# Long convolution: two blocks' products written slot-innermost and reduced over neighbouring elements

**Profiler page.** How to read it: one execution, slowest core, us unless ns; L and a number is a source line. 1 busy time by engine, 2 the same in 40 slices (tenths; PEclk the granted TensorE clock), 3 DMA queues, 4 the chain that set the end, 5 groups by cost and what they waited for, 6 DMA issues and landing times. The chain is left out here.

```text
span 1849.9 us, 31170 instructions
## 1 busy us (share of the span) xinstructions
PE 1570.4 (85%) x8720; PEld 1153.6 (62%) x8721; DVE 1251.1 (68%) x2486; ACT 768.3 (42%) x1716; POOL 916.7 (50%) x1061
## 2 busy tenths in 40 slices
PE   4699999999999999999838988989997945999984
PEld 4678887878777878887624544545555935443431
DVE  5588887788877789788649998998896278000000
ACT  3566676666676667577611111111112300322221
POOL 0154444444444444344547878778883000566653
PEclk9799999999999999999979999999997555999997
DMA  4222212222212222211252111112111294344442
GB/s 172 80 83 88 106 56 90 93 94 93 98 56 89 94 95 102 89 69 67 103 185 88 43 50 50 43 43 57 43 48 70 108 314 162 73 74 79 75 74 46
DMA packets 104471, 163.76 MB, mean 89 GB/s; under 512 B 30192, under 2 KB 56816, under 8 KB 104112
## 3 DMA queue, kind: packets, MB, share of 16 engines
q1 hardware_dynamic: 90832, 134.78, 21.6%
q0 software_dynamic: 9376, 19.55, 5.9%
q10 hardware_dynamic: 4160, 8.39, 1.3%
HBM read 125.91 MB, written 35.74 MB: 87 GB/s over the span
## 5 line engine op out<-in xcount | busy, mean ns | idle before, releaser
L1264 PE MATMUL conv_whole<-kv,toep 128*128 128x512 f32 x640 | 353.9, 635 | 47.8 <-DVE prods L1204 47.8
L820 PE MATMUL ring<-xn_hi,win_hi 128*128 128x256 f32 x1088 | 326.3, 300 | 5.1 <-DVE xn_lo L606 2.6
L820 PE MATMUL ring<-xn_lo,win_hi 128*128 128x256 f32 x1088 | 312.2, 287 | 0.0
L820 PE MATMUL ring<-xn_hi,win_lo 128*128 128x256 f32 x1088 | 311.6, 286 | 0.0
L377 POOL TENSOR_TENSOR yz<-ysum,zs 128x256 f32<-128x256 f32 x128 | 120.2, 939 | 309.8 <-DVE ysum L713 309.8
L619 DVE SCALAR_TENSOR_TENSOR xc<-xraw,convw,xc 128x256 f32<-128x256 f32 x384 | 239.0, 687 | 0.0
L820 PEld LDWEIGHTS ring<-xn_hi,win_hi 128*128 128x128 f32 x1088 | 211.8, 195 | 21.3 <-issue 11.8
L1266 PEld LDWEIGHTS conv_half<-kv,toep 128*128 128x128 f32 x640 | 124.2, 194 | 158.2 <-issue 158.2
L820 PEld LDWEIGHTS ring<-xn_lo,win_hi 128*128 128x128 f32 x1088 | 212.6, 195 | 0.7
L820 PEld LDWEIGHTS ring<-xn_hi,win_lo 128*128 128x128 f32 x1088 | 211.5, 194 | 0.0
L487 ACT ACTIVATE mix<-mix,cum_neg 128x256 f32<-128x256 f32 (+1 forms) x512 | 183.9, 442 | 5.7 <-POOL mix L398 5.3
(11 more groups left out here) (248 smaller groups left out, 3352.6 us busy)
## 6 DMA issues: line engine op xcount, KB each, us to landing
mix<-sums SPq DMA_DIRECT2D x64, 768.0 KB, 5.0
xt<-in_x SPq DMA_DIRECT2D x16, 512.0 KB, 3.2
xr<-in_x SPq DMA_DIRECT2D x16, 512.0 KB, 3.3
x<-xr SPq DMA_DIRECT2D x16, 512.0 KB, 2.8
ke<-in_ctx SPq DMA_DIRECT2D x32, 256.0 KB, 3.3
x<-x ACTq DMA_DIRECT2D x4, 2048.0 KB, 20.3
toep<-padded SPq DMA_DIRECT2D x32, 256.0 KB, 3.1
xn<-xn_r SPq DMA_DIRECT2D x32, 256.0 KB, 2.0
```

The lines of the kernel that those rows point to most:

```text
L820: mm = nc.tensor.matmul(out, l[a], r[b], start=i == 0, stop=i == len(pairs) - 1)
L1264: nc.tensor.matmul(yw[lb][:], toep[:, u, (lb - mb) * P:(lb - mb + 1) * P], kv[:, u, mb, 0:WB], start=mb == 0, stop=mb == lb)
```

**Old kernel.**

| what | before |
|---|---|
| time, median of 3 runs | 1855.04 us |
| the profiled execution: its time / its span | 1851.85 us / 1849.9 us |
| TensorE busy, share of the span | 1570.4 us, 85% |
| VectorE busy | 1251.1 us, 68% |
| GpSimd busy | 916.7 us, 50% |
| first, second, third product of a block (L1204, L1209, L1214), mean | 281, 678, 544 ns |
| stretch 1000 to 1180 us, inside the convolution: TensorE / VectorE / GpSimd busy | 159.17 / 162.00 / 143.63 us |
| the same stretch: granted TensorE clock | 0.97 |

**Computes.**

```python
kv = jnp.einsum('bhil,bhjl->bijhl', k_, v_)          # k and v are both ctx
y = irfft(rfft(kv, 2 * L) * rfft(ssm_kernel, 2 * L))[..., :L]
out = y + kv * D[None, None, None, :, None]
out = jnp.einsum('bijhl,bhil->bjhl', out, q_)         # q is the normalised x
x = x + out
```

**Patch.** Blocks 1 and 3 get a tile of their own, woven, of 176 positions with 8 slots each, the slot innermost. Their products have the same operands as before, but neighbouring results now go to addresses 8 elements (32 bytes) apart. The third product of slots 5 to 7 runs past the 128th position into 48 positions more instead of into slots of its own, so one tensor_reduce over 8 neighbouring slots writes 176 sums, and a new tensor_tensor adds the 48 of the overhang to the first 48. Blocks 0 and 2 keep their layout, in a prods of half the size.

```diff
-        prods = sb("prods", [P, KD, RSUM * GB])
-        ot = sb("ot", [P, 2, KD, GB])
+        prods = sb("prods", [P, KD // 2, RSUM * GB])
+        SLOTS_W = SHIFTS + BACK
+        OB = GB + BACK * BATCH
+        woven = sb("woven", [P, KD // 2, OB, SLOTS_W])
+        ot = sb("ot", [P, 2, KD, OB])
...
-                    r0 = prods[:, lb, 0:1]
+                    on_pool = lb in POOL_SUMS
+                    r0 = prods[:, lb // 2, 0:1] if on_pool else woven[:, lb // 2, 0, 0:1]
+                    slot, item = (GB, 1) if on_pool else (1, SLOTS_W)
...
-                    nc.vector.tensor_tensor(prods[:, lb, WB:WB + GB].rearrange("p (s g) -> p s g", s=2),
+                    nc.vector.tensor_tensor(over(r0, WHOLE * slot, [part_r, [HB * item, 2], [item, HB]]),
...
-                    nc.vector.tensor_tensor(prods[:, lb, 0:WB].rearrange("p (s g) -> p s g", s=WHOLE),
+                    nc.vector.tensor_tensor(over(r0, 0, [part_r, [slot, WHOLE], [item, GB]]),
...
-                    nc.vector.tensor_tensor(over(r0, SHIFTS * GB + BATCH, [part_r, [2 * GB + BATCH, BACK], [1, GB]]),
+                    nc.vector.tensor_tensor(over(r0, SHIFTS * slot + BATCH * item,
+                                                 [part_r, [(2 * GB if on_pool else 1) + BATCH * item, BACK], [item, GB]]),
...
-                        nc.vector.tensor_reduce(ot[:, u, lb, :], over(r0, 0, [part_r, [1, GB], [GB, RSUM]]), AX.X,
+                        nc.vector.tensor_reduce(ot[:, u, lb, :], woven[:, lb // 2], AX.X, ALU.add).then_inc(sum_ext, 1)
+                        dve.wait_ge(sum_ext, len(DVE_SUMS) * h + DVE_SUMS.index(lb) + 1)
+                        nc.vector.tensor_tensor(ot[:, u, lb, 0:BACK * BATCH], ot[:, u, lb, 0:BACK * BATCH], ot[:, u, lb, GB:OB],
                                                 ALU.add).then_inc(sum_dve, 1)
```

More of the change, by code:

```diff
@@ L1054, in long_conv @@
         prod = sem("prod")
-        sum_dve, sum_pool = sem("sum_dve"), sem("sum_pool")
+        sum_dve, sum_ext, sum_pool = sem("sum_dve"), sem("sum_ext"), sem("sum_pool")
         o_turned = sem("o_turned")
@@ L1107, in sums @@
                 at = POOL_SUMS.index(lb)
-                r = lambda a, b: prods[:, lb, a * GB:b * GB]
+                r = lambda a, b: prods[:, at, a * GB:b * GB]
                 pool.wait_ge(prod, PRODS * (KD * h + lb + 1))
@@ L1117, in sums @@
                 wait_for(pool, o_turned, h - 1)
-                nc.gpsimd.tensor_tensor(ot[:, u, lb, :], r(0, 1), r(1, 2), ALU.add).then_inc(sum_pool, 1)
+                nc.gpsimd.tensor_tensor(ot[:, u, lb, 0:GB], r(0, 1), r(1, 2), ALU.add).then_inc(sum_pool, 1)
             def body(h, u, it, first, last):
@@ L1160, in _ @@
             nc.vector.memset(prods[:], 0.0).then_inc(cleared, 1)
-            dve.wait_ge(cleared, 1)
+            nc.vector.memset(woven[:], 0.0).then_inc(cleared, 1)
+            dve.wait_ge(cleared, 2)
             def norm(g):
@@ L1250, in turn_o @@
                 for lb in range(KD):
-                    mm = nc.tensor.transpose(op[:, lb * P:(lb + 1) * P], ot[:, u, lb, :], ident[:])
+                    mm = nc.tensor.transpose(op[:, lb * P:(lb + 1) * P], ot[:, u, lb, 0:GB], ident[:])
                 mm.then_inc(o_turned, 1)
```

**After the run.** The kernel now needs 1.6% more time.

The changed kernel takes 1883.82 us (median of 4 runs, 1879.51 to 1884.45) against 1853.97 us before: a ratio of 1.0156, 95% interval 1.0137 to 1.0174. It is 29.9 us slower.

The account below looks back on a forecast made before the run. In the convolution TensorE was taken to wait only for VectorE's first product of a block, 47.8 us in all. Ordinary rounds' 20 us, woven rounds' 9 and a few more summed to about 32: 1823 us, range 1808 to 1857.

Parts of the forecast that it names:

- The reduction loses its stride: Convolution, VectorE reduction of 1408 elements: 2605 ns at a 512-byte stride becomes 1.62 us over neighbouring elements, 0.98 us less.
- What a block gets shorter: Convolution rounds: net 0.79 us a block, about 20 us over 26 ordinary rounds, 9 us over six with statistics woven in.
- Shorter waits give a few microseconds more: Rounds with statistics woven in: matmuls after waits up to 3.5 us take twice their duration; shorter waits save a few microseconds.
- The addition of 48 elements costs 0.19 us: New VectorE addition after the reduction: put at 0.19 us, as 32 elements in such a step take 191 ns.
- Scattered writes are free: Convolution products written at a 32-byte stride: assumed to cost nothing extra, leaving net 0.79 us a block.
- The forecast's rival: Product writes cost 0.62 ns an element, like strided reads: 0.64 us more, net 0.15 us a block, about 1849 us.
- its worst case: A scattered write doubles an element's 1.04 ns: 1.06 us more a block, 1864 us; chance of any slower kernel 0.18.
- Only block 3's chain counts in an ordinary round: Ordinary convolution rounds: only block 3's 0.79 us lies ahead of TensorE's wait of 1.02 us.
- A slower kernel would come from writes at double price: Convolution's scattered product writes: strongest way to a slower kernel, net 0.27 us lost 32 times, 1864 us; slower's chance 0.18.
- the forecast's own slow case: Scattered product writes doubling an element's 1.04 ns, net 0.27 us lost 32 times, giving 1864 us.

**Why the prediction was wrong.**

The forecast was 1823 us, a gain of about 32 us; the kernel became 29.9 us slower, 1883.82 us.

**The main cause: the small addition was held up by GpSimd, on top of scattered writes that were not free.** In the stretch of the convolution, from the first round's first VectorE product to the first product of the last block (435.54 us before, 462.62 after, so 27.1 more), the contiguous reduction gave 29.9 us (measured with it alone: 405.63). The scattered writes took 23.3 back (428.94 without the addition). The addition took 33.7 more: 11.1 as an instruction that is not held up (440.02 with the same sums done by a tensor_reduce), and 22.6 for being held until GpSimd's kv product, its 3.44 us multiplication for the next round, ended. -29.9 + 23.3 + 11.1 + 22.6 = 27.1. The shares depend on the order in which they are taken: with the old writes in place the held addition costs 37.8 us (443.44 against 405.63), and the scattered writes on top of it 19.2. The writes and the addition had to come together for the whole loss: with the addition not held up the kernel took 1860.59 us, 0.25% above before, and with the old writes 1863.91, 0.39% above. Neither was faster.

Step by step:

- *The reduction loses its stride and falls from 2605 ns to 1.62 us, 0.98 less.* Right: 1619 ns. The rate came from short contiguous reductions elsewhere in the same kernel, and it held at 1408 elements.
- *What a block gets shorter, net 0.79 us, counts once in 26 ordinary rounds and twice in six others, 29 us.* The path was right in the ordinary rounds: with the reduction alone, 0.98 us less a block, such a round went from 12.88 to 11.91 us, and the 22 of them gave 21.5 us. So the reduction did stand in TensorE's way. In the nine other rounds it gave 8.4 us, 0.94 a round and so about one block's share, not two. That 29.9 us of gain for 0.98 us a block lies near the forecast's 32 for 0.79 is partly luck: by the forecast's own count 0.98 us would have been worth 37.
- *Shorter waits give a few microseconds more, as slow matmuls follow them.* This term came to nothing. With the reduction alone the three longest waits stayed at 3.4 to 3.5 us, and TensorE was busy 387.90 us in the stretch against 387.68 before. After the change there were four waits of 4.3 to 4.8 us and 392.69 us, so of TensorE's 27.1 us more in the stretch 5.0 are slower matmuls and 22.1 longer waits. How slow, the kernel before shows: behind a wait of 3.52 us the granted clock was 0.50 from 1114 to 1119 us, the lower of its two levels (1.2 of 2.4 GHz), and a matmul of 512 columns took 1.06 to 1.22 us instead of 0.59.
- *The addition of 48 elements costs 0.19 us.* This is one of the two steps whose failure turned the gain into a loss. Undisturbed it took 0.21 us, but block 3's took 0.95 to 1.08 us in 21 of the 22 ordinary rounds, 3.45 once and 1.00 on average: its two inputs both lie in SBUF, and it ended with GpSimd's kv product each time. The price was taken from a multiplication of 32 columns in another stage, 16 times 191 to 192 ns, with no GpSimd instruction beside any of them. The kernel before had the warning, among the small statistics instructions; this is its timeline:

```profile
1110.14 3.44 POOL L1101 TENSOR_TENSOR kv<-ke 128x1536 f32<-128x1536 f32 x1
1112.57 1.04 DVE L1177 SCALAR_TENSOR_TENSOR shift_b<-mv_b,rstd_b 128x8 f32<-128x8 f32 x1
```

  Eight columns took 1.04 us and ended at 1113.61, with GpSimd's product at 1113.58; the shortest of the four executions of that line took 0.17.
- *Scattered writes are free.* This is the other such step, and the case on which the forecast rested: the writes took 427 ns more for 512 elements, 321 for 384, 105 for 128, so 0.83 ns an element and 0.85 us a block. The forecast's rival, a write as dear as a strided read at 0.62 ns an element, was near and still too cheap; its worst case, 1.04 ns, was too dear. Either failed step was enough to lose the gain: with the measured prices of writes and undisturbed addition, 0.98 - 0.85 - 0.21 leaves a loss of 0.08 us a block, an estimate, and with the old writes the held addition alone made the kernel 0.39% slower.
- *Only block 3's chain counts in an ordinary round.* True before, not after. Once block 3's addition ended with GpSimd's product, the round ran through GpSimd: block 1's products and reduction, block 2's products, GpSimd's sums, its kv product, 13.68 us a turn where a round of before took 12.88. Therefore the writes of block 1 cost time, and those of block 3 vanished in the wait. With the old writes a turn took 13.04 to 13.16 us, 0.52 to 0.64 less, where block 1's products ahead of its reduction were shorter by 0.69 (2.06 us from the first product to the reduction after the change, 1.37 with the old writes).
- *A slower kernel would come from writes at double price, 1864 us.* The direction was named, but this was not the whole of it: with the writes at their real price and the addition not held up the kernel took 1860.59 us. The other 23 us were a wait for another engine, which no case of the forecast had. The range ended at 1857, below even the forecast's own slow case.

**What to carry to other kernels.**

Before a small VectorE instruction is put on the chain that another engine waits for, look at what GpSimd does at that moment: an instruction with two SBUF inputs can last until GpSimd's running one ends, whatever its own size (1.03 us instead of 0.21 for 48 columns), and the same sums by a tensor_reduce were not held up (0.26 us each time). Price a strided write at least like a strided read until the trace shows otherwise (0.83 and 0.70 ns an element here); moving the stride from the reader to the writer saves little when nearly as many elements are written as were read: 0.98 us less for 1408 reads, 0.85 more for 1024 writes. And a wait that couples two engines can make a new loop, in which the work that mattered before is hidden and other work counts.

**What the runs showed of the hardware.**

- VectorE's writes to SBUF at a stride of 32 bytes cost 0.83 ns an element more than contiguous ones (1101 against 674 ns for 512), with one input from PSUM in both cases. Its reads at a stride of 512 bytes had cost 0.70 ns more ((2605 - 1619) / 1408), in a reduction that wrote 128 sums instead of 176. The Trainium skill, page "SBUF — State Buffer", section "Door 1: The DMA port swizzle", tells of 16-byte lines in SBUF, where each access that crosses to a new line pays. Both strides here cross a line at every element, and both pay, which agrees with it; no run here has a stride within a line, so where the price begins is not shown.
- Not only the new addition was held: after the change statistics instructions of 8 columns with two SBUF inputs took up to 3.34 us (0.16 undisturbed). Nor are two inputs needed: in the kernel before, a tensor_scalar of 8 columns, with one input in SBUF, took 1.76 us (0.15 undisturbed) and ended at 987.91, with GpSimd's kv product at 987.88:

```profile
984.44 3.44 POOL L1101 TENSOR_TENSOR kv<-ke 128x1536 f32<-128x1536 f32 x1
...
986.15 1.76 DVE L110 TENSOR_SCALAR var_b<-mv_b 128x8 f32<-128x8 f32 x1
```

- tensor_reduce, and the products with one input in PSUM, kept their durations beside the same GpSimd instructions: 1.59 to 1.62 us for the reduction over 1408 elements in all 64 blocks, 1.06 to 1.13 us for the scattered product of 512.
